# A second mixture that computes only the chosen pairs, in blocks, with its routing moved into the feed-forward part of a decoder

### What does this kernel compute?

```python
logits = xt @ gate_w.T                       # 2048 tokens, 8 experts
top_v, top_i = jax.lax.top_k(logits, 2)
top_w = jax.nn.softmax(top_v, axis=-1)
w_dense = zeros.at[arange(T)[:, None], top_i].add(top_w)
g = einsum('td,edf->tef', xt, w_gate)        # 128 -> 256, every expert
u = einsum('td,edf->tef', xt, w_up)
h = silu(g) * u
y = einsum('tef,efd,te->td', h, w_down, w_dense)
x = x + tanh(g_ffn[1]) * y                   # xt is the layer norm of x
```

### What does the change do?

The second mixture becomes like the first: the chosen pairs alone are computed, in 39 blocks of 128 pairs (block indices g from 39 to 77). Each unit is routed once its last layer norm is done: rows, transposes, logits, choice, ranks within the experts, slots, and eight indirect stores of 128 rows (`pool_unit_scatter`). Units 0 and 1 are routed in the feed-forward part, before the blocks; units 2 and 3 in full only between the first nine blocks. A table that says which expert and which rows block i takes is made three times: blocks 0 to 8 from units 0 and 1, blocks 9 to 16 with unit 2, blocks 17 to 38 with unit 3. The second mixture's blocks have no bias matmul. The last shift of the decoder (beta times the gate) is added to x on GpSimd early in the decoder, and the rest of that layer norm goes from GpSimd to VectorE (`dve_final`). The copy of the second half of the attention weights of a decoder unit goes from VectorE to ScalarE. A second table in DRAM is filled with zeros (8.3 MB) during the attention. The answers are added to x at the end, chunk by chunk, and stored by two queues.

```diff
@@ -45,6 +44,8 @@
 NB = (2 * B * N + E * (BLK - 1)) // BLK
 NB2 = NB - NB1
 SPARE = 8
+PHASES = ((0, NB1), (NB1, NB2), (0, 9), (9, 8), (17, NB - 17))
+FIRST, MIDDLE = (0, 2), (3,)
...
+        def block_loads(sp, m):
 
             for i in range(NB):
-                if i == 0:
...
-                g = sp.value_load(TG[0:1, i:i + 1], min_val=0, max_val=E * EB + SPARE - 1)
+                        sp.wait_ge(s(f"xg_done{k}"), 16 + 16 * QB * (6 if i == 0 else B))
+                if m == 1 and i in (0, 9, 17):
+                    for u in ((0, 1), (2,), (3,))[(0, 9, 17).index(i)]:
+                        sp.wait_ge(s(f"u_scat{u}"), 16 * 2 * CH)
+                at = sp.value_load(TG[m][0:1, i:i + 1], min_val=0, max_val=E * EB + SPARE - 1)
                 if i >= XBUF:
-                    sp.wait_ge(s(f"y_stored{i % YBUF}"), 16 * ((i - XBUF) // YBUF + 1))
...
+        def pe_block_up(pe, g, e):
+            m = g // NB
...
+            for k, (l_, r_) in enumerate(((XH, W1HI), (XL, W1HI), (XH, W1LO))):
+                l = pe.matmul(bU[g % 2][:, :], l_[m][g % 2], r_[m][:, w], start=k == 0, stop=m == 1 and k == 2)
+            if m == 0:
+                l = pe.matmul(bU[g % 2][:, :], SEL, BIAS1[:, ds(e * 2 * H, 2 * H)], start=False, stop=True)
+            l.then_inc(s("up_ready"), 1)
...
+        def pool_block_scatter(pool, g):
+            m = g // NB
+            pool.wait_ge(s("yo_done"), g + 1)
+            pool.indirect_dma_start(
+                out=YD[m], out_offset=bass.IndirectOffsetOnAxis(XB[m][g % XBUF][:, D + 1:D + 2].bitcast(u32), 0),
+                in_=YO[m][g % YBUF], in_offset=None, bounds_check=2 * CAP - 1, oob_is_err=False
+                ).then_inc(s(f"y_stored{g % YBUF}"), 16)
 
         def pe_blocks(pe):
...
+        def pool_shift(pool, k):
+
+            xs = X[:, k * W:(k + 1) * W].rearrange("p (t d) -> p t d", d=D)
+            pool.wait_ge(s("dconst"), 1)
+            pool.wait_ge(s("dy_ready"), U * (k + 1))
+            pool.tensor_tensor(xs, xs, BC[:, 6, :].unsqueeze(1).to_broadcast([128, U * QB, D]), ALU.add
+                               ).then_inc(s("beta_done"), 1)
+
+        def dve_final(dve, k):
+
+            fc = s("dfin_chain")
+            tiles = range(k * U * QB, (k + 1) * U * QB)
             dve.wait_ge(s("rstd_ready"), G_FF[k] + 1)
-            for t in range(k * U * QB, (k + 1) * U * QB):
-                l = dve.tensor_scalar(YR[:, t * D:(t + 1) * D], YR[:, t * D:(t + 1) * D], MV[:, t, 0:1], RSTD[:, t:t + 1],
-                                      ALU.subtract, ALU.mult)
-            l.then_inc(s("dfin_ready"), 1)
-
...
+        def dve_unit_rows(dve, u):
+
+            dve.wait_ge(s("rstd_ready"), G_DEC[u] + 1)
+            for t in range(CH):
+                tile = u * CH + t
+                l = dve.tensor_scalar(PAYU[u][:, t, :, 0:D], X[:, tile * D:(tile + 1) * D].unsqueeze(1).to_broadcast([128, 2, D]),
+                                      MV[:, tile, 0:1], RSTD[:, tile:tile + 1], ALU.subtract, ALU.mult)
+            l.then_inc(s("u_rows"), 1)
...
+        def pe_unit_route_transposed(pe, u):
+            pe.wait_ge(s("u_rows"), u + 1)
+            if u >= 2:
+                pe.wait_ge(s("u_slot"), 2 * u)
+                pe.wait_ge(s("cnt_done"), u + 1)
+            for t in range(CH):
+                l = pe.transpose(bW[u][:, t * T:(t + 1) * T], PAYU[u][:, t, 0, 0:D], ident[:, :])
+            l.then_inc(s("u_xt"), 1)
...
+        def dve_unit_choice(dve, u):
+
+            waits_alone(dve, s("ident_ready"), (s("u_pow"), U_POW * u), (s("u_lg"), u + 1))
+            for t in range(CH):
+                i = dve.max(out=TOPU[:, t, :], in_=bW[u][:, t * E:(t + 1) * E])
+            i.then_inc(s("u_top"), 1)
+            waits_alone(dve, s("ident_ready"), (s("u_top"), u + 1))
+            for t in range(CH):
+                i = dve.max_index(out=WHICHU[:, t, :], in_max=TOPU[:, t, :], in_values=bW[u][:, t * E:(t + 1) * E])
+            i.then_inc(s("u_which"), 1)
+            dve.wait_ge(s("u_which"), u + 1)
+            full = [128, CH, 2, E]
+            dve.tensor_tensor(PICKU[:, :, :, :], WHICHU[:, :, 0:2].unsqueeze(3).to_broadcast(full),
+                              IOTAE[:, :].unsqueeze(1).unsqueeze(1).to_broadcast(full), ALU.is_equal).then_inc(s("u_pick"), 1)
+
+        def dve_unit_carry(dve, u):
+
+            c = s("u_carry")
+            at_least(dve, s("u_rank"), u)
+            at_least(dve, s("cnt_ready"), u + 1 if u >= 2 else 0)
+            dve.tensor_copy(CARRYU[:, 0, :], CARRYU[:, CH, :]).then_inc(c, 1)
+            dve.wait_ge(s("u_pick"), u + 1)
+            dve.tensor_tensor(SELMU[:, :, :], PICKU[:, :, 0, :], PICKU[:, :, 1, :], ALU.add).then_inc(c, 1)
+            for t in range(CH):
+                dve.wait_ge(c, U_CARRY * u + 2 + t)
+                dve.tensor_tensor(CARRYU[:, t + 1, :], CARRYU[:, t, :], SELMU[:, t, :], ALU.add).then_inc(c, 1)
...
+        def pool_unit_weight(pool, u):
+
...
+            at_least(pool, s("u_pay"), U_PAY * u)
+            pool.tensor_tensor(DIFFU[:, :], TOPU[:, :, 1], TOPU[:, :, 0], ALU.subtract).then_inc(c, 1)
+            pool.wait_ge(c, U_POW * u + 1)
+            pool.tensor_tensor(DEXPU[:, :], EULER[:, 0:CH], DIFFU[:, :], ALU.pow).then_inc(c, 1)
+            pool.wait_ge(c, U_POW * u + 2)
+            pool.tensor_scalar(DINVU[:, :], DEXPU[:, :], 1.0, None, ALU.add).then_inc(c, 1)
+            pool.wait_ge(c, U_POW * u + 3)
+            pool.tensor_tensor(DINVU[:, :], DINVU[:, :], MINUSU[:, :], ALU.pow).then_inc(c, 1)
...
+        def dve_unit_slots(dve, u):
+
+            c = s("u_slot")
+            full = [128, CH, 2, E]
+            dve.wait_ge(s("u_rank"), u + 1)
+            at_least(dve, s("cnt_ready"), u + 2 if u else 0)
+            dve.tensor_tensor(WHEREU[:, :, :, :], PICKU[:, :, :, :],
+                              bW[u][:, 32:32 + CH * E].rearrange("p (t e) -> p t e", e=E).unsqueeze(2).to_broadcast(full),
+                              ALU.mult).then_inc(c, 1)
+            dve.wait_ge(c, 2 * u + 1)
+            dve.tensor_reduce(SLOTU[:, :, :], WHEREU[:, :, :, :], AX.X, ALU.add).then_inc(c, 1)
+            c = s("u_pay")
+            dve.wait_ge(s("u_pow"), U_POW * (u + 1))
+            dve.tensor_scalar(PAYU[u][:, :, 0, D], DINVU[:, :], GATE[:, 3:4], None, ALU.mult).then_inc(c, 1)
+            dve.wait_ge(s("u_slot"), 2 * u + 2)
+            dve.tensor_copy(PIDXU[u][:, :, :], SLOTU[:, :, :]).then_inc(c, 1)
+            dve.wait_ge(c, U_PAY * u + 1)
+            dve.tensor_tensor(PAYU[u][:, :, 1, D], PAYU[u][:, :, 0, D], DEXPU[:, :], ALU.mult).then_inc(c, 1)
+
+        def pool_unit_scatter(pool, u, first, last):
+            for j in range(first, last):
+                t, w = divmod(j, 2)
+                waits_alone(pool, s("fill1_done"), (s("u_index"), UNITS), (s("u_pay"), U_PAY * (u + 1)), at=16)
+                pool.indirect_dma_start(out=XG[1], out_offset=bass.IndirectOffsetOnAxis(PIDXU[u][:, t, w:w + 1].bitcast(u32), 0),
+                                        in_=PAYU[u][:, t, w, :], in_offset=None).then_inc(s(f"u_scat{u}"), 16)
 
...
+            dve_unit_normalised(dve, first + 3)
+            dve_final(dve, 0)
+            dve_final_stats(dve, 0)
+            dve_unit_fed(dve, first + 1)
+            dve_unit_stats(dve, first + 1)
+            dve_unit_rows(dve, 0)
+            dve_final(dve, 1)
+            dve_final_stats(dve, 1)
+            dve_unit_choice(dve, 0)
+            dve_unit_carry(dve, 0)
+            dve_unit_fed(dve, first + 2)
+            dve_unit_slots(dve, 0)
+            dve_unit_rows(dve, 1)
+            dve_unit_stats(dve, first + 2)
+            dve_unit_fed(dve, first + 3)
+            dve_unit_choice(dve, 1)
+            dve_unit_carry(dve, 1)
+            dve_final(dve, 2)
+            dve_unit_slots(dve, 1)
+            dve_table_counts(dve, 2, bW[1], 64)
+            for part in range(3):
+                dve_table(dve, 2, part)
+            dve_final_stats(dve, 2)
+            dve_unit_stats(dve, first + 3)
+            dve_unit_rows(dve, 2)
+
+        def dve_blocks1(dve):
+            dve_block_lo(dve, NB)
+            dve_block_lo(dve, NB + 1)
+            for i in range(NB):
+                dve_block_gated(dve, NB + i)
+                if i + 2 < NB:
+                    dve_block_lo(dve, NB + i + 2)
+                if i == 0:
+                    dve_unit_choice(dve, 2)
+                    dve_unit_carry(dve, 2)
+                if i == 1:
+                    dve_final(dve, 3)
+                if i == 2:
+                    dve_unit_slots(dve, 2)
+                    dve_table_counts(dve, 3, bW[2], 64)
+                    dve_table(dve, 3, 0)
+                if i == 3:
+                    dve_final_stats(dve, 3)
+                    dve_table(dve, 3, 1)
+                if i == 4:
+                    dve_unit_rows(dve, 3)
+                    dve_table(dve, 3, 2)
+                if i == 6:
```

(135 more changed lines are left out.)

606 lines of the change are left out of this document (219 added, 387 removed).

### What does the profiler show before the change?

One profiled execution on the slowest core, in us unless ns is written; L12 is line 12 of the kernel. 1 busy time (PEld: TensorE's weight loads), 2 busy tenths in 40 slices (PEclk: granted clock), 3 DMA queues, 4 the chain that ended last, 5 costly groups with the idle time before them and its releaser, 6 DMA issues. The chain is left out here.

```text
span 731.2 us, 14527 instructions
## 1 busy us (share of the span) xinstructions
PE 614.8 (84%) x4293; PEld 500.7 (68%) x4293; DVE 453.0 (62%) x1831; ACT 333.5 (46%) x1046; POOL 319.1 (44%) x549
## 2 busy tenths in 40 slices
PE   2979989897988989788799994388798798999997
PEld 2757666675766767566577883267575687888886
DVE  3565767666666666666463331889864787575754
ACT  2646465565655656545445653255543121322221
POOL 6244446465564556544566443336763341000000
PEclk9999999999999999998999998599999899999999
DMA  8009800101000010000112212401100000000000
GB/s 258 18 7 317 310 24 9 30 6 33 3 16 23 12 28 8 23 1 13 43 47 82 72 45 76 135 15 43 30 1 0 1 1 15 1 2 13 0 15 16
DMA packets 33737, 32.81 MB, mean 45 GB/s; under 512 B 3516, under 2 KB 25437, under 8 KB 33666
## 3 DMA queue, kind: packets, MB, share of 16 engines
q1 hardware_dynamic: 26578, 24.81, 11.3%
q0 software_dynamic: 2432, 4.77, 1.8%
q10 hardware_dynamic: 4656, 2.36, 1.1%
HBM read 17.59 MB, written 14.79 MB: 44 GB/s over the span
## 5 line engine op out<-in xcount | busy, mean ns | idle before, releaser
L653 POOL TENSOR_SCALAR ARENA<-ARENA,RCP 128x128 f32<-128x128 f32 (+1 forms) x256 | 112.7, 457 | 149.0 <-DVE RCP L616 149.0
L505 ACT ACTIVATE ARENA<-ARENA,NEGM 128x128 f32<-128x128 f32 (+1 forms) x256 | 114.1, 447 | 137.6 <-DVE NEGM L594 137.6
L1334 PE MATMUL bank<-XT,SPLITS 128*128 (+1 forms) x384 | 99.9, 411 | 7.9 <-DVE ARENA L1262 7.9
L1334 PEld LDWEIGHTS bank<-XT,SPLITS 128*128 128x128 f32 x384 | 72.7, 196 | 23.4 <-DVE ARENA L1262 8.8
L1388 ACT ACTIVATE ARENA<-bank 128x512 f32<-128x512 f32 x64 | 38.2, 598 | 106.3 <-PE bank L1334 106.0
L594 DVE CUSTOM_DVE_ANT_0 ARENA<-bank,MB 128x128 f32<-128x128 f32 (+1 forms) x256 | 75.9, 351 | 15.3 <-PE bank L328 14.1
L305 PE MATMUL bank<-SPLITS 128*128 128x256 f32 x384 | 63.9, 303 | 13.1 <-DVE SPLITS L559 10.3
L305 PEld LDWEIGHTS bank<-SPLITS 128*128 128x128 f32 x384 | 50.5, 193 | 34.1 <-issue 21.1
L328 PE MATMUL bank<-ARENA 64*128 64x128 f32 (+1 forms) x512 | 60.7, 356 | 9.9 <-ACT ARENA L456 9.9
L616 DVE RECIPROCAL RCP<-RSUM 128x4 f32<-128x4 f32 x64 | 11.4, 178 | 92.1 <-ACT ARENA L505 91.3
L357 PE MATMUL bank<-ARENA 128*64 128x256 f32 (+1 forms) x512 | 56.1, 339 | 12.9 <-DVE ARENA L512 12.1
(11 more groups left out here) (280 smaller groups left out, 1208.8 us busy)
## 6 DMA issues: line engine op xcount, KB each, us to landing
slots<-WT SPq DMA_DIRECT2D x1, 8320.0 KB, 30.0
RAW<-slots SPq DMA_DIRECT2D x39, 65.0 KB, 1.9
W1RAW<-in_L_ffn_W SPq DMA_DIRECT2D x8, 256.0 KB, 2.7
CS<-in_ctx SPq DMA_DIRECT2D x8, 128.0 KB, 2.1
X<-in_x ACTq DMA_DIRECT2D x4, 256.0 KB, 11.5
ARENA<-answers SPq DMA_DIRECT2D x4, 256.0 KB, 5.6
W1RAW<-in_L_ffn_w_gate SPq DMA_DIRECT2D x8, 128.0 KB, 2.1
W1RAW<-in_L_ffn_w_up SPq DMA_DIRECT2D x8, 128.0 KB, 2.2
```

Source lines behind the costliest of these rows:

```text
L505: act.activation(SP[k][:, c:c + w], SP[k][:, c:c + w], ACT.Exp, bias=NEGM[k][:, i:i + 1], scale=-1.0, accum_out=RSUM[k][:, i:i + 1]).then_ ...
L653: last = pool.tensor_scalar(SP[k][:, c:c + w], SP[k][:, c:c + w], RCP[k][:, i:i + 1], 1.0, ALU.mult, ALU.mult)
L1334: l = pe.matmul(bank[:, :], l_[:, wc], r_[:, ds(c * W, W)], start=n == 0, stop=n == 2)
```

### How long did it take before?

| what | before |
|---|---|
| time, median of 3 runs | 734.9 us (731.37 to 736.59) |
| the profiled execution's own time | 732.96 us |
| its span in the profile | 731.2 us |
| TensorE matmul busy | 614.8 us (84%) |
| VectorE busy | 453.0 us (62%) |
| ScalarE busy | 333.5 us (46%) |
| GpSimd busy | 319.1 us (44%) |
| from 580 to 640 us: PE, DVE, ACT, POOL busy | 56.21, 41.95, 15.54, 11.77 us |
| from 640 to 700 us: PE, DVE, ACT, POOL busy | 60.00, 41.18, 16.64, 2.03 us |
| from 440 to 460 us: PE, DVE, ACT, POOL busy; granted clock | 7.18, 5.21, 4.37, 6.63 us; 0.78 |

### Faster or slower?

The edit saved 2.9% of the run time.

The changed kernel takes 712.6 us (median of 4 runs, 708.6 to 713.3) against 735.4 us for the kernel before (4 runs). The ratio is 0.971, with a 95% interval from 0.968 to 0.975: 2.9% faster. The span of the profiled execution goes from 731.2 to 711.4 us.

A forecast was written before the change was run, and what follows sets the result against it. TensorE, nearly full for 167 us of dense mixture, was to run 39 blocks after routing, with stalls from GpSimd and VectorE. 586 + 3 + 62 + 32 + 15 = 698 us, 691 with stall hidden, 694 measured; range 672 to 716.

The forecast's parts named there:

- The gap before the first block: Before the second mixture: 11 us of dependent steps, eight scatters at 1.5 us, 5 us to land, load and split; first matmul near 586 us.
- The decoder unmoved: Decoder: the last feed-forward unit ends at about 558 us, as in the kernel before; nothing counted for work moved there.
- The pace of the blocks: Second mixture: 1.6 us per block on TensorE without bias matmuls, from 1.93 us in the first mixture; 39 blocks about 62 us.
- The stall in the first blocks: First nine blocks: 32 us for GpSimd's 16 scatters and two weight chains, overlapping some 25 us of VectorE choices and tables.
- the ring of four answers: Answer buffers in the second mixture: hide a few us of stall, lowering the span from 698 to 691 us.
- The tail: End of the kernel, from the last scatter through four chunks of additions and the store: 15 us.
- The way to be slower: Second mixture: routing chains, GpSimd's scatters and a low TensorE clock add up, 50 us more, 745 us; slower by over 1%: 0.03.

### Why was the prediction right in its direction and missed 19 us?

The prediction was 694 us (672 to 716), the time is 712.6 us. The direction held, and the range held the time near its upper end. One step of the mechanism failed, that the decoder does not move; the block pace was mis-sized, and two of the steps that fit do so with some luck.

**Main cause.** The second mixture computes 39 blocks of chosen pairs at 1.75 us each, 68 us, in place of 167 us of dense work; but behind the decoder's last feed-forward unit the kernel still takes 146.1 us, against 173.5 us before. These 27.4 us less, minus a decoder that ends 7.6 us later, are the 19.8 us by which the span is shorter. What was given back, 78 us behind the decoder, is time in which TensorE has too few rows to work on. The largest part that a run took apart hangs on GpSimd, which must issue 32 scatters of 1.26 us each: with 28 of them left out the kernel took 684.2 us, and with all 32 and otherwise the same work 708.5 us, 24.3 us more. Another 16.7 us are the tail (last scatter, loading back, additions, store): from TensorE's last matmul to the end of the span it is 18.1 us now and was 4.7 us before, as the dense kernel's sums ran beside its matmuls. The rest, some 37 us, is put down to the dependent routing steps, the landing and loading of rows and TensorE's lower clock by the trace alone; these were not taken apart, but for 1.4 to 2.7 us of the clock.

**The gap before the first block.** Predicted: from the last feed-forward unit to the first up matmul 28 us (11 us of steps, eight scatters at 1.5 us, 5 us to land and load). Measured: 565.33 to 596.26 us, 30.9 us. Right within 3 us, but with luck, as the parts differ. The scatters go at 1.26 us, but 14 and not 8 were still to be issued: only two of unit 0's eight had been, the last of them ended at 573.4 us, and unit 1's weights waited behind them, with VectorE idle for 3.4 us until they came. With one scatter of eight for units 0 and 1 the stretch to the first transpose fell from 28.7 to 19.3 us.

**The decoder unmoved.** This step failed. The sum put the last feed-forward unit at 558 us, as before the change; it came at 565.3 us, 7.6 us later than the 557.75 us before. Half a microsecond is older than the decoder, 1.6 us lie in its attention parts, and 5.4 us in the feed-forward part: from its first to its fourth unit 29.3 us instead of 23.8. There VectorE now carries the last layer norm, the rows and the first routing: it is busy for 18.0 us of the 20 from 540 to 560 us (9.0 before), and the 4.6 us that it idled ahead of the third unit are gone. The prediction counted nothing for the work that it placed there, neither the routing nor the layer norm that moved to VectorE. The lines, the kernel before first (first and third unit, then the stretch from 540 to 560 us), then the changed one (first and third unit; L1514 and L1286 are the same addition in the two kernels):

```profile
533.92 0.69 DVE L1514 TENSOR_TENSOR ARENA<-bank,W2S 128x512 f32<-128x512 f32 x1
...
549.70 0.69 DVE L1514 TENSOR_TENSOR ARENA<-bank,ARENA 128x512 f32<-128x512 f32 x1 [4.59 <-PE bank L1639]
...
540.00:560.00 20.00, 17.47 (x105) 12.72 (x104) 9.04 (x39) 7.01 (x11) 12.86 (x11) 1.00 0.00 1
...
536.07 0.69 DVE L1286 TENSOR_TENSOR ARENA<-bank,W2S 128x512 f32<-128x512 f32 x1
...
559.25 0.68 DVE L1286 TENSOR_TENSOR ARENA<-bank,ARENA 128x512 f32<-128x512 f32 x1
```

Part of the 5.4 us is TensorE's clock: it stood for 2.0 us until VectorE had the counts of unit 0's routing, its granted clock was 0.63 from 560 to 564 us, and the last unit's 32 matmuls then took 5.4 us instead of 3.8, 1.6 us more. That VectorE's added work is the cause of it all is read from the trace; no run took it out again. In the changed kernel four steps of the layer norm took 3.2 us beside GpSimd's arithmetic and 1.1 us without it:

```profile
540.69 3.23 DVE L1308 SCALAR_TENSOR_TENSOR ARENA<-ARENA,MV,BC 128x128 f32<-128x128 f32 x4 [0.16 <-POOL RSTD L726]
...
570.06 1.13 DVE L1308 SCALAR_TENSOR_TENSOR ARENA<-ARENA,MV,BC 128x128 f32<-128x128 f32 x4
```

The Trainium skill ("SBUF — State Buffer", section "Who interferes with whom") says that a VectorE instruction with two inputs in SBUF contends with a GpSimd instruction that reads SBUF. The trace agrees: GpSimd's multiplication and addition of a unit's scale and shift start at 540.62 and 541.98 us, and from 570 to 571.3 us it only issues scatters. By the durations (3.23 and 3.07 us for the first two units, 1.13 us for the third) this costs about 2 us for each of the first two units.

**The pace of the blocks.** Predicted 1.6 us from the first mixture's 1.93 us less the bias matmuls; measured 1.75 us, so 68.2 us instead of 62, 6.2 us more over 39 blocks. TensorE sets this pace, as assumed (busy for 19.57 us of the 20 from 660 to 680 us, at a granted clock of 1.00); the blocks without bias matmuls are faster by 0.18 us and not by 0.33. The size was off, the mechanism was right.

**The stall in the first blocks.** Predicted 3 + 32 us, of which 7 us were taken off as hidden in the ring of four answers. Measured: from the first up matmuls to the last scatter 98.5 us, less 39 blocks at 1.75 us, is 30.3 us, so 28 us predicted against 30.3. The 16 scatters of units 2 and 3 are most of it (with two of 16 left the stretch from first to last answer fell from 87.8 to 71.4 us). That the size fits is in part luck. GpSimd's share was priced at 32 us and is 26 us (16 scatters at 1.26 us and two chains of 2.8 us for the pairs' weights, as two of the four steps of a chain take 0.2 us and not 1 us); against that, the sum has no term for the landing and loading behind the last scatter of units 2 and 3, over which the chain that ended last runs for 5.1 us each time. What the ring of four answers hides was not measured, as no run had a smaller one; a larger ring hides no more: with eight buffers the stretch was 89.0 us. Moving one step ahead did not help either: with the reciprocal deviation of unit 3 made before the second answer, VectorE's wait of 7.0 us fell to 1.6 us and the stretch was 89.3 us.

**The tail.** Predicted 15 us from the last scatter to the end of the span, measured 16.7 us.

The misses add up: 7.3 us of decoder (565.3 against 558), 2.9 us of gap, 6.2 + 2.3 us from first matmul to last scatter, 1.7 us of tail, 20.4 us, and the span is 20.4 us above the 691 us of the sum. All of them have the same sign, which is why the time lies near the range's end.

**The way to be slower** was that chains, scatters and the low clock add up for 50 us more (from 694 us this gives 744 us, the prediction wrote 745). They do overlap in part: the 28 scatters that were left out would be 35.3 us one behind the other, and 24.3 us were gained. The clock did fall as foreseen: it was 0.50 from 568 to 604 us, where TensorE had little to do behind the decoder (busy for 1.45 us from 568 to 572 us and not at all from there to 580 us). At the start of the blocks this costs little: with 52 matmuls for nobody put into the gap, the stretch from first transpose to first answer fell from 12.9 to 10.2 us. In the blocks the clock was low with and without them, so its cost there is not shown; an estimate from the 14.5 us that TensorE was busy at granted clocks of 0.50 to 0.85, from 616 to 624 and from 644 to 656 us, gives 5 us at most.

### What carries over to other kernels?

When dense work is replaced by gathered work, price the table first: how many scatters one engine has to issue, what else stands in that engine's queue, and which block waits for the last of them. A third of the arithmetic may be worth little while GpSimd issues the rows at 1.26 us per 128. Routing that is moved into a stage "beside" TensorE has to be added up on VectorE in that stage, stretch by stretch; here VectorE was busy for 9 us more in a stretch of 20 us, and the stage grew by 5.4 us. And a run that leaves work out is compared by stretches inside the trace and against a control with the same additions, not by its total.

### What did the runs show of the hardware that was not expected?

Here a second large DMA issued right behind another on the same queue stopped the engine that issued it. In the kernel with one scatter of eight for units 2 and 3, a fill of 2 MB was issued by ScalarE right behind the fill of the second table (8840 KB in the trace; the 8.3 MB in the description of the change is the size of the first table's fill):

```profile
139.38 0.63 ACTq L1915 DMA_DIRECT2D slots<-WT  x1
...
140.05 14.34 ACTq L1918 DMA_DIRECT2D answers<-WT  x1
...
154.49 0.60 ACT L474 ACTIVATE ARENA<-bank 128x512 f32<-128x512 f32 x1 [13.40 <-issue]
```

The issue took 14.3 us instead of 0.6, ScalarE's next activation waited 13.4 us for it, and the first mixture's last scatter came at 462.3 us instead of 449.8 us. The 8840 KB fill alone costs the attention nothing that can be seen (PE busy from 120 to 180 us: 51.35 us with it, 51.30 us before), and neither does the 2 MB fill when it is issued three sequences later (0.53 us for the issue). Why the issue is held was not tried.
